# Decay exponents of a state-space layer: from matmuls to broadcast rows, relu and exp

### Which function is being tuned?

```python
A_cum = jnp.cumsum(Ac, axis=-1)            # Ac = A * dt, per head
Lmat = jnp.exp(segsum(Ac))                 # exp(cs[l] - cs[s]) where s <= l, else 0
Y_diag = jnp.einsum('bclhn,bcshn,bhcls,bcshd->bclhd', Cc, Bc, Lmat, Xc)
```

### Which lines change?

The sums go to DRAM as one float32 row per head. In state_space a DMA broadcasts 512 of them to 128 partitions, a step's row two steps ahead, in four buffers. ScalarE makes relu(column - row) for six 128x128 blocks, with the column as a per-partition bias, and then one exp of the negative over all 768 columns. The relu keeps what lies above the diagonal finite, and the causal zeros are multiplied into the C*B blocks on GpSimd in state_inputs, before these are stored. The columns are made by 12 small transposes per half. The chain on GpSimd that split the sums into bfloat16 parts goes away, and the C*B staging gets two buffers.

```diff
 # state_inputs
-        cbt = sb("cbt", [P, 4, TRI], F32)
+        cbt = sb("cbt", [P, 2, 4, TRI], F32)
...
+                sp.wait_ge(cs_ok, 2)
+                sp.dma_start(sh.d_cs[:, :], cs[:, 0:HALF]).then_inc(cs_st, 16)
...
+                def causal(g, r):
+                    pool.wait_ge(out_ok, 4 * (g + 1))
+                    for c in (0, S):
+                        pool.tensor_tensor(cbt[:, r, :, c:c + P], cbt[:, r, :, c:c + P],
+                                           tri[:, 0, :].unsqueeze(1).broadcast_to([P, 4, P]),
+                                           ALU.mult).then_inc(masked, 1)
...
 # state_space, SyncE
+                def load_decay(g, s, first):
+                    if not first:
+
+                        sp.wait_ge(fall_ok, NFALL * (NS * g + s - 3))
+                    at = placed(sp, head(g, s))
+                    c = s // HPG * CHUNK
+                    sp.dma_start(csl[:, s % 4, :], sh.d_cs[bass.ds(at, 1), c:c + CHUNK].rearrange(
+                        "h c -> (h c)").partition_broadcast(P)).then_inc(csl_ld[s % 4], 16)
...
 # state_space, TensorE
-                        exponents(k, g1, s1, first and s < 2)
...
 # state_space, ScalarE
+                        act.wait_ge(csl_ld[s1 % 4], 16 * (NS // 4 * g1 + s1 // 4 + 1))
                         for b in range(2):
-                            act.wait_ge(seg_ok, 2 * (k - 1) + b + 1)
-                            act.activation(lm[:, s1 % 2, b, :], b_seg[b][:, 0:TRI], ACT.Exp).then_inc(exp_ok, 1)
+                            t = q1 * NT + 2 * b
+                            for c, (l, col) in enumerate(((0, sh.cs[:, bass.ds(j1, 1), t]),
+                                                          (1, sh.nrest[:, bass.ds(j1, 1), t // 2]),
+                                                          (1, sh.cs[:, bass.ds(j1, 1), t + 1]))):
+                                at = (2 * b + l) * P
+                                act.activation(lm[:, s1 % 2, b, c * P:(c + 1) * P], csl[:, s1 % 4, at:at + P],
+                                               ACT.Relu, bias=col, scale=-1.0).then_inc(fall_ok, 1)
+                        act.wait_ge(fall_ok, NFALL * k)
+                        m = lm[:, s1 % 2, :, :].rearrange("p b c -> p (b c)")
+                        act.activation(m, m, ACT.Exp, scale=-1.0).then_inc(exp_ok, 1)
...
 # state_space, VectorE
-                        dve.wait_ge(exp_ok, 2 * k)
+                        dve.wait_ge(exp_ok, k)
```

More of the change, by code:

```diff
@@ L26 @@
 TRI = 3 * P
-SEG_R, SEG_L, SEG_X = 0, HALF, 2 * HALF
-SEG_W = 2 * HALF + HALF // 2
 CTAPS = 4
@@ L36 @@
 LN_EPS = 1e-5
-MASKED = -1e30
 def after(eng, sem, value):
@@ L72, in _ @@
             pool.memset(sh.ident[:, :], 0.0).then_inc(s_set, 1)
-            pool.memset(sh.mask[:, :], 0.0).then_inc(s_set, 1)
             pool.memset(sh.onesf[:, :], 1.0).then_inc(s_set, 1)
             pool.memset(sh.neghalf[:, :], -0.5).then_inc(s_set, 1)
-            pool.wait_ge(s_set, 4)
+            pool.wait_ge(s_set, 3)
             pool.affine_select(out=sh.ident[:, :], in_=sh.ident[:, :], compare_op=ALU.not_equal, fill=1.0,
                                base=0, pattern=[[-1, P]], channel_multiplier=1).then_inc(s_sel, 1)
-            pool.affine_select(out=sh.mask[:, :], in_=sh.mask[:, :], compare_op=ALU.is_ge, fill=MASKED,
-                               base=0, pattern=[[1, P]], channel_multiplier=-1).then_inc(s_sel, 1)
         @block.sync
@@ L293, in state_inputs @@
         tri = sb("tri", [P, 2, P], F32)
-        zero = sb("zero", [H, 1], F32)
         cs = sb("cs", [H, CS_W], F32)
-        rest = sb("rest", [H, CS_W], F32)
-        rows = sb("rows", [H, 6, SEG_W], BF16)
         pin = [ps(f"pin{c}") for c in range(NC)]
@@ L301, in state_inputs @@
         b_z, b_dt, b_cs = prod[0:2], prod[2], [prod[0], prod[1], prod[3]]
+        b_ccs, b_rest = prod[0], prod[1]
         par_ld = sh.sem(n + "params_loaded")
@@ L308, in state_inputs @@
         prod_ok, out_ok = sh.sem(n + "product_ready"), sh.sem(n + "product_copied")
-        cbt_st = sh.sem(n + "cbt_stored")
+        cbt_st = [sh.sem(f"{n}cbt_stored{r}") for r in range(2)]
         entered = sh.sem(n + "act_step_entered")
@@ L315, in state_inputs @@
         csp_ok, cs_ok = sh.sem(n + "cumsum_ready"), sh.sem(n + "cumsum_copied")
-        rows_set, chain, rows_st = sh.sem(n + "rows_set"), sh.sem(n + "split_chain"), sh.sem(n + "rows_stored")
-        NCHAIN = 13
+        cst_ok, col_ok, cs_st = sh.sem(n + "cumsum_turned"), sh.sem(n + "cumsum_columns"), sh.sem(n + "cumsum_stored")
+        masked = sh.sem(n + "product_masked")
         acc_ld = sh.sem(n + "rows_loaded")
@@ L347, in load, with store @@
                         sp.dma_start(raw[:, r, i, :, :], winv[:, :, bass.ds(at, P)]).then_inc(w_ld[r][i], 16)
-                def store(g):
+                def store(g, r):
                     at = placed(sp, g)
-                    sp.wait_ge(out_ok, 4 * (g + 1))
+                    sp.wait_ge(masked, 2 * (g + 1))
                     sp.dma_start(sh.d_cbt[bass.ds(at, 1), :, :].rearrange("g p c -> (g p) c"),
-                                 cbt[:, :, :].rearrange("p b c -> p (b c)")).then_inc(cbt_st, 16)
+                                 cbt[:, r, :, :].rearrange("p b c -> p (b c)")).then_inc(cbt_st[r], 16)
                 prepare.load(sp)
@@ L370, in _ @@
                     :, half * HT:(half + 1) * HT, :]).then_inc(acc_ld, 16)
-                store(0)
+                sp.wait_ge(cs_ok, 2)
+                sp.dma_start(sh.d_cs[:, :], cs[:, 0:HALF]).then_inc(cs_st, 16)
+                store(0, 0)
                 with sp.Fori(2, G // 2) as pair:
@@ L374, in _ @@
                         load(2 * pair + r, r)
[L375 to L379, removed]
+                        store(2 * pair + r - 3, 1 - r)
                 for g in range(G - 3, G):
-                    store(g)
-                sp.wait_ge(cbt_st, 16 * G)
-                sp.wait_ge(rows_st, 16)
+                    store(g, g % 2)
+                for r in range(2):
+                    sp.wait_ge(cbt_st[r], 16 * G // 2)
+                sp.wait_ge(cs_st, 16)
                 sp.wait_ge(acc_ld, 16)
@@ L404, in _ @@
                                    base=0, pattern=[[-1, P]], channel_multiplier=1).then_inc(tri_ok, 1)
-                pool.memset(rows[:, 0:3, SEG_L:], 1.0).then_inc(rows_set, 1)
-                pool.memset(rows[:, 3:6, 0:SEG_L], 1.0).then_inc(rows_set, 1)
-                pool.memset(zero[:, :], 0.0).then_inc(rows_set, 1)
-                low(1, 1)
[L412 to L433, removed]
@@ L434, in _ @@
-                assert c == NCHAIN
-                low(5, 1)
-                with pool.Fori(3, G // 2) as pair:
+                def causal(g, r):
[4 more added lines that the diff above has]
+                                           ALU.mult).then_inc(masked, 1)
@@ L437, in _ @@
+                low(1, 1)
+                low(2, 0)
+                pool.wait_ge(tri_ok, 3)
+                causal(0, 0)
+                low(3, 1)
+                causal(1, 1)
+                with pool.Fori(2, G // 2) as pair:
                     for r in range(2):
                         low(2 * pair + r, r)
+                        causal(2 * pair + r - 2, r)
+                for r in range(2):
+                    causal(G - 2 + r, r)
             @block.tensor
@@ L495, in beside_second @@
                 def beside_second(c):
+                    if c == 1:
+                        pe.wait_ge(cs_ok, 3)
+                        for t in range(HT):
+                            mm = pe.transpose(b_ccs[:, t * H:(t + 1) * H], cs[:, t * P:(t + 1) * P],
+                                              sh.ident[0:H, 0:H])
+                        mm.then_inc(cst_ok, 1)
+                        for b in range(HT // 2):
+                            mm = pe.transpose(b_rest[:, b * H:(b + 1) * H], cs[:, HALF + b * P:HALF + (b + 1) * P],
+                                              sh.ident[0:H, 0:H])
+                        mm.then_inc(cst_ok, 1)
                     if c == 2:
-                        pe.wait_ge(cs_ok, 3)
+                        pe.wait_ge(col_ok, 2)
                 prepare.turn(pe)
@@ L521, in tanh, with copy, body @@
                     act.activation(bc[:, r, c // NQ, chunk(c)], cb[:, c, :], ACT.Tanh).then_inc(tanh_ok, 1)
-                def copy(g, b):
+                def copy(g, r, b, uses):
                     act.wait_ge(prod_ok, 4 * g + b + 1)
-                    after(act, cbt_st, 16 * g)
-                    act.activation(cbt[:, b, :], prod[b][:, 0:TRI], ACT.Copy).then_inc(out_ok, 1)
-                def body(g, r, load, first=False, last=False):
+                    after(act, cbt_st[r], 16 * uses)
+                    act.activation(cbt[:, r, b, :], prod[b][:, 0:TRI], ACT.Copy).then_inc(out_ok, 1)
+                def body(g, r, load, first=False, last=False, uses=0):
                     for c in range(NC):
@@ L548, in body @@
```

(59 more changed lines are left out.)

### What does the profiler show before the change?

How to read it: one execution, slowest core, us unless ns; L and a number is a source line. 1 busy time by engine, 2 the same in 40 slices (tenths; PEclk the granted TensorE clock), 3 DMA queues, 4 the chain that set the end, 5 groups by cost and what they waited for, 6 DMA issues and landing times. The chain is left out here.

```text
span 2404.1 us, 33857 instructions
## 1 busy us (share of the span) xinstructions
PE 2185.6 (91%) x10864; PEld 1621.1 (67%) x10864; DVE 1589.5 (66%) x2301; ACT 1077.3 (45%) x1957; POOL 1009.8 (42%) x779
## 2 busy tenths in 40 slices
PE   5979999999999996997999999999995788888598
PEld 3867777778778774776777877777773333333477
DVE  5857666676676655875676676666664887785553
ACT  2644344344344332453443443443441677776332
POOL 2513443443443432412543543543533555663433
PEclk9989999999999997998999999999997889899799
DMA  3242110130110103333110111100102634442523
GB/s 109 78 135 67 41 46 18 45 98 18 45 46 18 46 1 98 123 99 121 55 29 27 54 41 66 55 28 27 55 1 79 144 89 118 110 104 54 162 87 105
DMA packets 162232, 164.75 MB, mean 69 GB/s; under 512 B 10016, under 2 KB 116640, under 8 KB 162080
## 3 DMA queue, kind: packets, MB, share of 16 engines
q1 hardware_dynamic: 162144, 163.67, 23.5%
HBM read 132.31 MB, written 31.33 MB: 68 GB/s over the span
## 5 line engine op out<-in xcount | busy, mean ns | idle before, releaser
L1030 DVE SCALAR_TENSOR_TENSOR s_cb<-s_b_hs,convp,s_cb 128x510 f32<-128x510 f32 (+2 forms) x384 | 286.8, 747 | 261.8 <-ACT s_cb L928 244.1
L989 POOL TENSOR_TENSOR s_h_lo<-s_hf,s_h_hi 128x512 fp32r<-128x512 f32 x128 | 165.0, 1289 | 460.2 <-ACT s_h_hi L955 460.2
L974 POOL TENSOR_TENSOR s_w_lo<-s_raw,s_w_hi 128x512 fp32r<-128x512 f32 x128 | 179.8, 1425 | 228.1 <-ACT s_w_hi L908 228.1
L955 ACT ACTIVATE s_h_hi<-s_hf 128x512 fp32r<-128x512 f32 x128 | 80.8, 631 | 428.6 <-DVE s_hf L1079 428.6
L1074 DVE SCALAR_TENSOR_TENSOR s_hf<-s_xs,dskip,s_b_y 128x512 f32<-128x512 f32 x128 | 95.6, 747 | 225.2 <-PE s_b_y L891 225.1
L934 ACT ACTIVATE s_xs<-s_cb 128x512 f32<-128x512 f32 x128 | 80.7, 631 | 321.9 <-DVE s_cb L1030 321.9
L1412 DVE TENSOR_REDUCE x_mx<-x_b_s 128x1 f32<-128x512 f32 x256 | 163.0, 661 | 63.1 <-PE x_b_s L1284 62.7
L248 PE MATMUL s_b_hs<-x_hi,s_w_hi 128*128 128x512 f32 x512 | 152.5, 420 | 20.9 <-POOL s_w_lo L974 20.3
L596 DVE SCALAR_TENSOR_TENSOR b_cb<-b_pin,convp,b_cb 128x510 f32<-128x510 f32 (+2 forms) x192 | 142.9, 745 | 38.4 <-ACT b_cb L538 28.3
L821 PE MATMUL s_b_out<-s_o_hi,s_h_hi 128*128 128x512 f32 x512 | 154.6, 424 | 13.3 <-DVE acc L1018 13.3
L1379 ACT ACTIVATE x_pt<-x_b_t 128x512 f32<-128x512 f32 x256 | 146.1, 601 | 40.0 <-PE x_b_t L1299 38.7
(11 more groups left out here) (187 smaller groups left out, 5241.2 us busy)
## 6 DMA issues: line engine op xcount, KB each, us to landing
s_raw<-in_winT SPq DMA_DIRECT2D x128, 256.0 KB, 3.3
s_raw<-in_woutT SPq DMA_DIRECT2D x64, 256.0 KB, 2.8
cbt_rows<-b_cbt SPq DMA_DIRECT2D x16, 768.0 KB, 3.6
s_cbt<-cbt_rows SPq DMA_DIRECT2D x32, 384.0 KB, 6.3
x_raw_q<-query_rows SPq DMA_DIRECT2D x48, 256.0 KB, 5.1
x_raw_k<-in_ctx SPq DMA_DIRECT2D x48, 256.0 KB, 5.3
b_raw<-in_winT SPq DMA_DIRECT2D x32, 256.0 KB, 4.1
m_raw<-in_gu SPq DMA_DIRECT2D x32, 256.0 KB, 3.1
```

The costliest lines, as they stand in the source:

```text
L955: act.activation(h_hi[:, s2 // HPG, s2 % HPG, :], hf[:, s2 % 2, :], ACT.Copy).then_inc(hhi_ok, 1)
L974: pool.tensor_tensor(w, src, hi.bitcast(F32), ALU.subtract).then_inc(lo_ok, 1)
L989: pool.tensor_tensor(h_lo[:, s2 // HPG, s2 % HPG, :], hf[:, s2 % 2, :], h_hi[:, s2 // HPG, s2 % HPG, :].bitcast(F32), ALU.subtract).then_i ...
L1030: dve.scalar_tensor_tensor(out=o, in0=two(b_hs[s % 2][:, :])[:, :, 0:S - d], scalar=sh.convp[:, bass.ds(j, 1), CTAPS - 1 - d], in1=o, op0= ...
```

### How fast was the old version?

| | before |
|---|---|
| median of 3 runs | 2404.9 us (2404.4 to 2407.58) |
| span of the profiled execution | 2404.1 us |
| TensorE busy | 2185.6 us (91%) |
| VectorE busy | 1589.5 us (66%) |
| ScalarE busy | 1077.3 us (45%) |
| GpSimd busy | 1009.8 us (42%) |
| state_space of the first half, 187 to 830 us: TensorE busy | 641.02 of 643 us |
| the same stretch: VectorE, ScalarE, GpSimd | 434.70, 276.04, 286.91 us |

### What was predicted before the run?

TensorE paced the steps at 11.12 us; afterwards the ScalarE-VectorE loop would, at 10.3. An average 0.6 us a step saved 77 us, the masks gave back about 5: 2333 us predicted, range 2290 to 2375.

### Did it help?

Slower: a run takes 0.84% more time than it did.

The changed kernel takes 2425.93 us (median of 4 runs, 2423.24 to 2432.57) against 2406.22 us: the ratio is 1.0084, 95% interval 1.0068 to 1.01. It is slower by 0.8%, although TensorE has 1000 matmuls less to do.

What follows compares the result with a forecast made beforehand.

Steps and rivals of the forecast that it cites:

- the phase boundaries: Before the last store of each preparing phase: GpSimd's two mask products, 1.29 us each, give back about 5 us.
- TensorE's saving: State-space steps: eight exponent matmuls hold TensorE 0.96 us; removing them from 128 steps is worth at most 123 us.
- the loop takes over: Normal state-space step: the ScalarE-VectorE loop comes to 10.3 us, TensorE alone would need 10.16, so the loop sets the pace.
- the loop without TensorE: Normal step before the change: without VectorE's 2.28 us wait for TensorE, the ScalarE-VectorE loop would need about 8.84 us.
- The relu's time: ScalarE: about 0.22 us between relus, 1.4 for six, 0.9 for the exp; 2.3 us, 1.45 more than before.
- the average of 0.6 us a step: State-space steps: a mean saving of 0.6 us per step, taken as 77 us in all.
- steps with weight copies save less: Steps with weight copies on ScalarE, where the skip product hardly waits, save less than a normal step's 0.8 us.
- the 0.8 that I forecast: A normal state-space step saves some 0.8 us once the ScalarE-VectorE loop sets the pace.
- The way to slower that I named: ScalarE's relus do not overlap, 0.37 us each; loop passes 11.3 us, time ends near 2430 us; slower 0.09.

### Why was the prediction wrong?

The prediction, 2333 us, took 77 us off for the steps and added 5 for the phase boundaries, the stretches up to the first skip product of each half. (A step is one of four heads and 512 tokens, a round has eight steps, a half has eight rounds.) The measured time is 2425.93 us, slower than before by 0.8%.

The main cause: six relus and an exp, 2.72 us instead of 0.86, were put into a loop of ScalarE and VectorE: convolution tap, convolution, two tanh, exp, mask product, skip and gate products, two copies, next tap. That loop took 8.5 us, and TensorE's pace covered it in a normal step (11.11 us), but not in the first round of each half or in step 6 of each round, where TensorE has less to do; there the 1.86 us were added in full. With that same work moved in ScalarE's order to where it waits for VectorE's convolution, the kernel took 2303.1 us, 123 us less than the changed kernel and 4.4% under the kernel before. With the relus left out it took 2316.49 us.

- **TensorE's saving was right and a little small.** I put the exponent matmuls at 0.96 us a step. With the loop out of the way a normal step went from 11.11 to 10.00 us, so they cost 1.11. The rest lies in what follows them: the next four matmuls took 1.04 us to the following group before the change (from 513.14 to 514.18 us in the trace), 0.90 after it (from 493.56 to 494.46).
- **That the loop takes over, and its 10.3 us in a normal step, were right, by two errors that cancel.** I put a relu 0.22 us behind the last and the loop without TensorE at 8.84 us. A relu takes 0.39 us and follows the last by 0.29, so ScalarE's part grew by 1.86 us and not by 1.45. The loop without TensorE was 8.5 us (10.36 - 1.86). The first round of the kernel before shows it: TensorE has no output tiles there, and its second and third pitches are 8.6 us; after the change they are 10.4.
- **The relu's time.** The Trainium skill, "ScalarE: Activation LUTs", section "What ACT_TABLE_LOAD costs", gives an instruction with a per-partition bias 280 ns plus 0.833 ns per column and an overlap of about 93 ns; an estimate from it is 387 ns for 128 columns, 294 apart. The trace agrees, with 390 ns and 290 apart.
- **The step that failed is the average of 0.6 us a step, and in it "steps with weight copies save less".** A normal step did save 0.75 us, near the 0.8 that I forecast. But of the five steps with weight copies two lost time (step 1 by 0.32 us, step 6 by 2.01), step 7 saved 0.05, and two saved as much as a normal step or more (step 5 0.75, step 0 1.09). The copies are not what tells them apart: the new work is hidden only as far as the skip product, VectorE's instruction that joins TensorE's product to the skip term, had waited for TensorE. Before the change it waited 2.98 us in step 0 and not at all in step 6, where TensorE projects no output tile, and step 6 went from 9.17 to 11.18 us. The first pitches of each half, from one skip product to the next, lost 1.9 us each for the same reason (8.1, 8.6, 8.6 to 9.9, 10.4, 10.4), and the first round as a whole 8.1 us, which I had put at nothing. A middle round kept 0.9 us of the forecast 4.8, and the two halves together ended 7.3 us longer.
- **A second loss came with it: TensorE, which now waits, at times loses its clock.** Twice a round it works out the statistics of a group, and there it now waits for VectorE's convolution or GpSimd's sum of squares, behind the late loop. Timeline of TensorE after, around one such wait:

```profile
470.94 1.05 PE L803 MATMUL s_b_hs<-onesf,s_sqsum 128*128 128x1 f32 x8 [1.46 <-DVE s_cb L1017]
471.85 1.76 PE L819 MATMUL s_b_out<-s_o_hi,s_h_hi 128*128 128x512 f32 x4
473.42 1.91 PE L819 MATMUL s_b_out<-s_o_lo,s_h_hi 128*128 128x512 f32 x4
475.12 1.32 PE L819 MATMUL s_b_out<-s_o_hi,s_h_lo 128*128 128x512 f32 x4
```

The same place one round earlier, where the wait is as long:

```profile
380.92 1.05 PE L803 MATMUL s_b_hs<-onesf,s_sqsum 128*128 128x1 f32 x8 [1.47 <-DVE s_cb L1017]
381.83 1.17 PE L819 MATMUL s_b_out<-s_o_hi,s_h_hi 128*128 128x512 f32 x4
382.85 1.08 PE L819 MATMUL s_b_out<-s_o_lo,s_h_hi 128*128 128x512 f32 x4
```

Busy time by engine in the stretches before, behind and after the wait at 470.94; the number after POOL's is the granted clock:

```profile
460.00:469.00 9.00, 9.00 (x45) 7.54 (x44) 5.89 (x8) 6.54 (x14) 3.91 (x3) 1.00 0.12 29
...
471.90:475.10 3.20, 3.20 (x9) 2.51 (x10) 1.79 (x4) 3.17 (x9) 1.02 (x1) 0.54 0.00 0
475.50:484.00 8.50, 8.50 (x42) 7.07 (x41) 4.96 (x7) 1.42 (x3) 2.28 (x2) 0.99 0.08 31
```

Behind the wait at 470.94 the granted clock is 0.54, near the 1.2 GHz level, and the first four matmuls take 1.57 us; behind the equally long one at 380.92 it stays at 1.00, the 2.4 GHz level (381.9 to 385.1 us), and they take 1.02. What it costs shows in step 2: 12.50 us where the clock fell, 11.01 where it did not. In each half the trace has this fall in three of the eight rounds, six times 1.5 us, so I estimate some 9 us in all; no run tested the clock by itself. Step 3 takes 11.12 and 11.06 us behind the two waits, so it is not the clock that keeps it above the loop's 10.36: in both, TensorE works without a gap from the late statistics to the next tap, and the tap waits for it (0.73 and 0.66 us). From 200 to 900 us the granted clock is 0.96 after the change, where 195 to 895 us before it showed 1.00; with the relus and the exp moved it is 1.00 again (200 to 840 us).

- **The boundaries cost 15.5 us, not 5, and half of that is the loop again.** I had counted the masks' own 2.6 us per phase and no more. From tap to tap the traces before and after split the 15.5 us: the two steps ahead of each first skip product are 1.8 to 1.9 us longer each, by the relus, 7.5 us in all; the second tap of each half comes 2.1 us later behind the first, at weights that landed late (in the first half ScalarE waits 4.88 us for them instead of 2.85), 4.1 in all; 3.9 lie ahead of the first taps, 0.2 and 3.7. With the masks left out, which take 2.5 to 3.0 us per group, the kernel took 8.8 us less than the changed kernel, and the first taps came 5.6 and 3.9 us earlier. Why the weights land later is open.
- **The way to slower that I named was not the one taken.** I had relus without overlap and a normal loop over 11.3 us, for 2430 us. They do overlap, and the normal loop is 10.36 us; that the measured time lies near this 2430 is chance, as it came from the steps without slack, the clock and the boundaries.

### What carries over to other kernels?

A busy share of 45% says nothing on whether an engine can take work: look for the loop of in-order engines that it stands in, and measure the loop where the pacing engine had least to do (here the first round of each half and step 6 of each round), not in the normal step. New work in such a loop is free only up to the wait that each single step shows, so count the steps without a wait one by one. Before the work is given up, look for a wait of the same engine that it fits into: here 2.7 us of relu and exp, moved into ScalarE's 2.4 us wait for the convolution, nearly fitted, and the change became worth 4.4%.

### What did the hardware show that I had not expected?

A VectorE product of two SBUF operands ran slower while GpSimd worked. From the timeline of after, GpSimd and then the gate product of step 6:

```profile
521.34 3.00 POOL L961 TENSOR_TENSOR s_o_lo<-s_raw,s_o_hi 128x512 fp32r<-128x512 f32 x2 [5.71 <-ACT s_o_hi L893]
...
521.67 1.52 DVE L1066 TENSOR_TENSOR s_hf<-s_hf,s_sg 128x512 f32<-128x512 f32 x1
```

It takes 1.52 us there and 0.69 at 500.15 us, where GpSimd does nothing; it is a link of the loop. Before the change it took 1.42 us in step 6 too. From 250 to 910 us all 23 gate products with GpSimd idle took 0.69 us, and 30 that lay beside its work almost throughout took 0.96 to 1.52. The skip product, which reads one operand from PSUM, took 0.74 to 0.75 us either way. The Trainium skill, "GPSIMD Engine Reference", section "Specifications", names the SBUF interfaces as shared with VectorE, with contention where a VectorE instruction has two SBUF inputs; the trace agrees.
